# One stream of key tiles in a cross-attention, instead of a scores part and two weighted-sum parts for each batch

## The chip, the cores and the metric
One core of a Trainium2 chip runs the kernel in one launch. The metric is the device time of that launch in microseconds (us), as the median of several executions. The trace comes from one further execution under the hardware profiler.

## The reference, cut to what matters
The block is a perceiver layer: cross-attention with a layer norm, a 16-head causal self-attention in bf16, and a feed-forward net with fake quantisation. Only the cross-attention changes. With 8 batches, 64 queries, 1601 keys, 512 features, 16 heads of 64:

```python
q = (layernorm(x) @ w_q).reshape(B, SQ, 16, 64)
k, v = jnp.split(context @ w_kv, 2, axis=-1)           # context: (8, 1601, 512)
scores = jnp.einsum('bqhd,bkhd->bhqk', q * SCALE, k)
attn = jax.nn.softmax(scores, axis=-1)
out = jnp.einsum('bhqk,bkhd->bqhd', attn, v).reshape(B, SQ, 1024)
x1 = x + (out @ w_out + b_out) * tanh(gate)            # then self-attention and feed-forward
```

The kernel multiplies w_k into the queries ("absorbed" queries, 512 features for each of 1024 head-query columns of a batch), takes scores against the raw context, sums the raw context with the softmax weights, and multiplies by w_v at the end. Each fp32 product is made of three: high by high, high by low, low by high part (`split3`, L98).

## The kernel before, in words
A batch's keys are KT = 13 tiles of 128 rows (the last has 65). Its 1024 columns are two halves of 512; a half of a batch is a unit, 16 units in all. For each (unit, tile) TensorE makes one scores group (`t_scores`, 12 matmuls: 4 feature chunks by 3 products) and one weighted-sum group (`t_pv`, 12 matmuls).

The prologue (L225) makes the absorbed queries. `attention` (L449) then goes by batches, in an order written out by hand for each engine; semaphores tie the engines together. Batches 1 to 6 run in loops.

- Part S of a batch (`pe_part_s` L810): for its 13 tiles, TensorE turns the context tile (`t_tr`, 4 transposes into PSUM bank 3) and makes the scores of both halves into banks 0 to 2. ScalarE copies the turned tile's high part (`a_ct` L521) and the scores (`a_scores` L531); VectorE makes the turned tile's low part (`v_ct` L582) and the running maximum (`v_max` L595).
- Part A (`pe_part_a` L794): the weighted sums of the first half, 13 tiles, into banks 4 to 7. Beside it VectorE and ScalarE make the weights of the second half: subtract the maximum (`v_sub` L611), exponential (`a_exp` L543), high part (`a_phi` L550), low part (`v_plo` L617). They also split the next batch's absorbed queries (`a_aq` L570, `v_aq` L630).
- Part S of the next batch, then part B (`pe_part_b` L819): the weighted sums of the second half, beside it the weights of the next batch's first half.

The natural rows of the context, for the weighted sums, are loaded a second time into a ring of NAT = 4 tiles and split by `a_nat` (L564) and `v_nat` (L624), which runs on VectorE for even k and on GpSimd for odd k. GpSimd also adds the weights up for the softmax denominator (`g_sum` L664), and issues the stores of finished sums (`g_store` L669) and of the quantised feed-forward weights (`g_w_store` L726). The largest absolute weight over the partitions comes from one all-reduce on GpSimd (L1321), for which VectorE waits at once (L706). SP issues the loads.

The maximum and the denominator of a unit go through transposes on TensorE (`t_max_rows` L754, `t_max_cols`, `t_den_rows`, `t_den_cols` L774), VectorE reduces (L600, L634) and ScalarE copies (`a_max` L538, `a_rec` L576); `v_out` (L649) scales the sums.

At the end `cross_pe` (L1154) multiplies the 32 pieces of the sums by w_v, then by w_out; self-attention and feed-forward follow. The order of part B on VectorE, for k in 0 to 12:

```python
v_sub(dve, 2 * b + 2, 0, k + 1, b + 1)
v_nat(dve, b, 1, k + NAT)          # even tiles
v_plo(dve, 2 * b + 2, 0, k)
```

Of the kernel before, what the change touches and what calls it, by code (L numbers as in the profile page):

```python
# [43 lines left out]
NAT = 4  # L44
RAWT = 4
QP = 2 * C
# [15 lines left out]
def nat_slot(half, k):  # L62


    return (k + 3 * half) % NAT


def nat_loads(u_pair, half, k):

    s = nat_slot(half, k)  # L70
    per = sum(nat_slot(h, x) == s for h in range(2) for x in range(KT))
    before = sum(nat_slot(h, x) == s for h in range(half + 1) for x in range(KT)
                 if h < half or x <= k)
    return (u_pair * per + before) * 16


def rawt_loads(b, k):

    s = k % RAWT
    per = sum(x % RAWT == s for x in range(KT))  # L80
    return (b * per + k // RAWT + 1) * 16
# [53 lines left out]
def build(nc, A):  # L135
    with ExitStack() as ctx:
# [17 lines left out]
        for name, shape, dt in (  # L154
                ("ident", [P, P], F32), ("ident_bf", [P, P], BF16),
                ("w_amax", [P, 2, HC], F32),
                ("amax", [P, 4], F32),
                ("gmax", [P, 4], F32),
                ("scale", [P, 4], F32), ("inv", [P, 4], F32),
                ("scores", [P, 2, KT, HALF], F32),  # L160
                ("p_hi", [P, KT, HALF], F32R), ("p_lo", [P, KT, HALF], F32R),
                ("aq_hi", [P, C, HQ], F32R), ("aq_lo", [P, C, HQ], F32R),
                ("nat_hi", [P, NAT, D], F32R), ("nat_lo", [P, NAT, D], F32R),
                ("nat_raw", [P, NAT, D], F32),
                ("rawt", [P, RAWT, D], F32),
                ("ct_hi", [P, 2, C, P], F32R), ("ct_lo", [P, 2, C, P], F32R),
                ("aq_raw", [P, 2, HALF], F32),
                ("mx", [P, 2, HALF], F32),
                ("mb", [P, 2, HALF], F32),
                ("acc", [P, 2, HALF], F32),  # L170
                ("rec", [P, HALF], F32),
                ("col", [P, 4, 4], F32),
                ("ostage", [P, C, HALF], F32),
                ("w_out", [P, 2, D], BF16),
                ("stats", [P, RT, 6], F32), ("mv", [P, RT, 2], F32),
                ("var", [P, RT], F32), ("std", [P, 2, RT], F32)):
            M[name] = mem.put(name, shape, dt)
# [4 lines left out]
        M["s_nat"] = [sem(f"nat_loaded{i}") for i in range(NAT)]  # L182
# [42 lines left out]
def prologue(nc, A, sem, mem, M, banks, dram):  # L225
# [40 lines left out]
    with nc.Block() as block:  # L266
# [25 lines left out]
        def _(pool):  # L292
# [10 lines left out]
            for n in range(J * C):  # L303
# [4 lines left out]
                cols = slice(2 * SQ * j, 2 * SQ * (j + 1))  # L308
                pool.tensor_copy(M["aq_hi"][:, c, cols], src).then_inc(s_b0, 1)
                pool.wait_ge(s_b0, 2 * n + 1)  # L310
                pool.tensor_tensor(M["aq_lo"][:, c, cols], src, M["aq_hi"][:, c, cols], ALU.subtract).then_inc(s_b0, 1)
# [137 lines left out]
def attention(nc, A, sem, mem, M, banks, dram):  # L449
# [7 lines left out]
    s_aq = [sem(f"aq_loaded{i}") for i in range(2)]  # L457
    s_tr, s_ct_hi, s_ct_lo = sem("ctx_transposed"), sem("ct_hi_ready"), sem("ct_lo_ready")
    s_aq_hi, s_aq_lo = sem("aq_hi_ready"), sem("aq_lo_ready")
# [8 lines left out]
    s_wp, s_wdone, s_wst = [sem("w_piece_loaded0"), sem("w_piece_loaded1")], sem("w_piece_done"), [sem("w_piece_stored0"), sem("w_piece_stored1")]  # L468
# [4 lines left out]
    ctx_rows = ctx_dram.rearrange("b s d -> (b s) d")  # L473

    def wait_nat_lo(eng, u, k):

        per = KT // 2 + (k % 2 == 0)
        eng.wait_ge(s_nlo[k % 2], per * u + k // 2 + 1)

    def wait_nat_slot(eng, b, half, k):  # L480

        if k >= NAT:
            wait_nat_lo(eng, 2 * b + half, k - NAT)
        else:
            was = [x for x in range(KT) if nat_slot(1 - half, x) == nat_slot(half, k)][-1]
            wait_nat_lo(eng, 2 * b + half - 1, was)

    def aq_pieces(k, first):

        return [i for i in ((2 * k, 2 * k + 1) if first else (k - 1,)) if 0 <= i < QP]  # L490

    FILL = [4, 6, 9, 12]


    def load_rawt(sp, b, k, first=False):
        if k >= RAWT:
            sp.wait_ge(s_tr, b * KT + k - RAWT + 1)
        elif not first:
            sp.wait_ge(s_tr, b * KT)
        sp.dma_start(rawt[0:kr(k), k % RAWT, :], ctx_dram[b, k * P:k * P + kr(k), :]).then_inc(s_rawt[k % RAWT], 16)  # L500

    def load_nat(sp, b, half, k, free=False):
        if not free:
            wait_nat_slot(sp, b, half, k)
        s, row = nat_slot(half, k), b * SK + k * P
        sp.dma_start(nat_raw[0:kr(k), s, :], ctx_rows[bass.ds(row, kr(k)), :]).then_inc(s_nat[s], 16)


    def load_aq(sp, b, i, first=False):
        if not (first and i < 2):  # L510
            sp.wait_ge(s_aq_lo, (b - 1) * QP + i - 1)
        c, half = i // 2, i % 2
        sp.dma_start(aq_raw[:, i % 2, :], absorbed_dram[b - 1, :, c, half * HALF:(half + 1) * HALF]).then_inc(s_aq[i % 2], 16)


    def a_ct(act, b, k):
        act.wait_ge(s_tr, b * KT + k + 1)
        if k >= 2:
            act.wait_ge(s_sc, 2 * KT * b + 2 * (k - 1))
        r = kr(k)  # L520
        act.activation(ct_hi[:, k % 2, :, 0:r], banks[3][:, :].rearrange("p (c n) -> p c n", c=C)[:, :, 0:r],  # L521
                       ACT.Copy).then_inc(s_ct_hi, 1)

    def a_scores(act, b, k, half, first=False):
        n = 2 * k + half
        act.wait_ge(s_sc, 2 * KT * b + n + 1)
        if not first:
            act.wait_ge(s_plo, KT * (2 * (b - 1) + half) + k + 1)
            act.wait_ge(s_sum, (KT - 1) * (2 * (b - 1) + half) + max(k, 1))
        r = kr(k)  # L530
        act.activation(scores[0:r, half, k, :], banks[n % 3][0:r, :], ACT.Copy).then_inc(s_out, 1)  # L531

    def a_max(act, b, first=False):
        for half in range(2):
            act.wait_ge(s_mb, 2 * b + half + 1)
            if not first:
                act.wait_ge(s_sub, KT * (2 * (b - 1) + half + 1))
# [81 lines left out]
    def v_nat(dve, b, half, k, engine=0):  # L619
        if k % 2 != engine:  # L620
            return
# [1281 lines left out]
```

## Time and profile before
| what | us |
|---|---|
| median of three executions (1707.48 to 1710.52) | 1709.02 |
| span of the profiled execution, first to last instruction | 1701.2 |
| TensorE busy | 1497.4 (88%) |
| VectorE busy | 1134.6 (67%) |
| ScalarE busy | 740.2 (44%) |
| GpSimd busy | 623.3 (37%) |
| first scores matmul begins | 99.6 |
| last weighted-sum matmul begins | 1477.0 |

The profiled execution is known by its span; the median lies 7.8 us above it. Busy shares are means over stages, so the tables by window say more than the table above. PE is TensorE's matmuls, PEld its weight loads, DVE VectorE, ACT ScalarE, POOL GpSimd.

### The profile page before, as it was taken

The numbers are of one execution on the slowest core, as the hardware profiler recorded it, in microseconds if no ns is written. First come the engines' busy times: TensorE is split into PE (matmuls) and PEld (weight loads), VectorE is DVE, ScalarE is ACT, GpSimd is POOL, SyncE is SP. The second block draws the span as 40 slices with busy tenths as digits, with TensorE's granted clock in tenths as the row PEclk, the third lists the DMA queues.
The fourth block names the chain that finished last, engine by engine and source line by source line (L and its number), as shares of the span: only waits on it lengthen the run. The fifth ranks groups of instructions, "written<-read, shape, count | busy, mean of one in ns | idle before, by whom it ended". The sixth has DMA issues, their size and how long they took to land. (4 is left out here: it accounts for less than half of the span.)

```text
span 1701.2 us, 22665 instructions
## 1 busy us (share of the span) xinstructions
PE 1497.4 (88%) x6882; PEld 1171.7 (69%) x6882; DVE 1134.6 (67%) x1445; ACT 740.2 (44%) x1256; POOL 623.3 (37%) x461
## 2 busy tenths in 40 slices
PE   5999778998999899989998998799989998987548
PEld 4878556776877687768776876587768776766233
DVE  5533784389539943994399447965995499474876
ACT  3422453255325532553355333532553255374555
POOL 3310441066107600850085007521751187251520
PEclk9999888999999999999999999899999998999768
DMA  5751222134313431343044314343344325687000
GB/s 171 221 146 47 75 90 56 35 103 133 105 41 109 127 106 39 109 135 106 31 123 125 102 38 126 109 136 103 109 133 142 96 78 177 216 313 165 3 1 25
DMA packets 112934, 182.96 MB, mean 108 GB/s; under 512 B 11448, under 2 KB 44728, under 8 KB 112848
## 3 DMA queue, kind: packets, MB, share of 16 engines
q1 hardware_dynamic: 104272, 158.44, 29.5%
q0 software_dynamic: 8576, 23.60, 4.9%
q8 instruction: 27, 0.44, 0.1%
q14 instruction: 59, 0.48, 0.1%
HBM read 147.92 MB, written 36.70 MB: 109 GB/s over the span
## 5 line engine op out<-in xcount | busy, mean ns | idle before, releaser
L100 PE MATMUL psum<-p_hi,nat_hi 128*128 128x512 f32 (+1 forms) x832 | 344.9, 415 | 67.3 <-DVE nat_lo L624 38.5
L624 POOL TENSOR_TENSOR nat_lo<-nat_raw,nat_hi 128x512 fp32r<-128x512 f32 x96 | 148.4, 1546 | 593.0 <-ACT nat_hi L564 592.2
L100 PE MATMUL psum<-aq_hi,ct_hi 128*128 128x512 f32 (+1 forms) x832 | 337.2, 405 | 24.6 <-DVE ct_lo L582 24.6
L664 POOL TENSOR_TENSOR acc<-scores,acc 128x512 f32<-128x512 f32 (+1 forms) x176 | 315.2, 1791 | 112.8 <-ACT scores L543 106.7
L102 PE MATMUL psum<-p_hi,nat_lo 128*128 128x512 f32 (+1 forms) x832 | 333.2, 400 | 0.0
L101 PE MATMUL psum<-p_lo,nat_hi 128*128 128x512 f32 (+1 forms) x832 | 333.0, 400 | 0.0
L102 PE MATMUL psum<-aq_hi,ct_lo 128*128 128x512 f32 (+1 forms) x832 | 327.9, 394 | 0.0
L101 PE MATMUL psum<-aq_lo,ct_hi 128*128 128x512 f32 (+1 forms) x832 | 326.8, 393 | 0.0
L531 ACT ACTIVATE scores<-psum 128x512 f32<-128x512 f32 (+1 forms) x208 | 124.2, 597 | 422.4 <-PE psum L102 422.4
L100 PEld LDWEIGHTS psum<-p_hi,nat_hi 128*128 128x128 f32 (+1 forms) x832 | 160.9, 193 | 127.1 <-DVE nat_lo L624 36.7
L617 DVE TENSOR_TENSOR p_lo<-scores,p_hi 128x512 fp32r<-128x512 f32 (+1 forms) x208 | 226.0, 1089 | 24.7 <-ACT p_hi L550 24.7
L611 DVE TENSOR_TENSOR scores<-scores,mb 128x512 f32<-128x512 f32 (+1 forms) x208 | 207.5, 1004 | 37.7 <-ACT mb L538 37.2
L543 ACT ACTIVATE scores<-scores 128x512 f32<-128x512 f32 (+1 forms) x208 | 130.4, 627 | 224.5 <-DVE scores L611 222.9
L595 DVE TENSOR_TENSOR mx<-scores,mx 128x512 f32<-128x512 f32 (+1 forms) x176 | 120.9, 687 | 153.9 <-ACT scores L531 153.7
L100 PEld LDWEIGHTS psum<-aq_hi,ct_hi 128*128 128x128 f32 (+1 forms) x832 | 154.3, 185 | 62.8 <-DVE ct_lo L582 16.4
L102 PEld LDWEIGHTS psum<-p_hi,nat_lo 128*128 128x128 f32 (+1 forms) x832 | 160.9, 193 | 36.2
L582 DVE TENSOR_TENSOR ct_lo<-psum,ct_hi 128x512 fp32r<-128x512 f32 (+1 forms) x104 | 69.7, 670 | 173.6 <-ACT ct_hi L521 173.6
L101 PEld LDWEIGHTS psum<-p_lo,nat_hi 128*128 128x128 f32 (+1 forms) x832 | 161.5, 194 | 30.8
L102 PEld LDWEIGHTS psum<-aq_hi,ct_lo 128*128 128x128 f32 (+1 forms) x832 | 153.8, 185 | 38.4
L101 PEld LDWEIGHTS psum<-aq_lo,ct_hi 128*128 128x128 f32 (+1 forms) x832 | 154.5, 186 | 33.9
L564 ACT ACTIVATE nat_hi<-nat_raw 128x512 fp32r<-128x512 f32 (+1 forms) x208 | 128.6, 620 | 75.2 <-DMA nat_raw<-in_ctx 58.0
L550 ACT ACTIVATE p_hi<-scores 128x512 fp32r<-128x512 f32 (+1 forms) x208 | 128.7, 619 | 2.0
(222 smaller groups left out, 1694.2 us busy)
## 6 DMA issues: line engine op xcount, KB each, us to landing
nat_raw<-in_ctx SPq DMA_DIRECT2D x192, 256.0 KB, 3.1
rawt<-in_ctx SPq DMA_DIRECT2D x96, 256.0 KB, 3.5
ctx_sums<-ostage POOLq DMA_DIRECT2D x16, 1024.0 KB, 6.8
aq_raw<-in_L_ffn_w SPq DMA_DIRECT2D x64, 256.0 KB, 3.4
scores<-ctx_sums SPq DMA_DIRECT2D x32, 512.0 KB, 6.7
absorbed_q<-stage SPq DMA_DIRECT2D x32, 448.0 KB, 4.3
aq_raw<-absorbed_q SPq DMA_DIRECT2D x56, 256.0 KB, 3.1
w_quantised<-w_out POOLq DMA_DIRECT2D x32, 128.0 KB, 3.7
```

What stands on the lines that cost most here:

```text
L100: mm(out, wh, xh, start=first, stop=False)
L101: mm(out, wh, xl, start=False, stop=False)
L102: return mm(out, wl, xh, start=False, stop=last)
L531: act.activation(scores[0:r, half, k, :], banks[n % 3][0:r, :], ACT.Copy).then_inc(s_out, 1)
L543: act.activation(scores[0:r, half, k, :], scores[0:r, half, k, :], ACT.Exp).then_inc(s_exp, 1)
L550: act.activation(p_hi[0:r, k, :], scores[0:r, half, k, :], ACT.Copy).then_inc(s_phi, 1)
L564: act.activation(nat_hi[0:r, s, :], nat_raw[0:r, s, :], ACT.Copy).then_inc(s_nhi, 1)
L595: dve.tensor_tensor(mx[0:r, half, :], scores[0:r, half, k, :], before, ALU.max).then_inc(s_mx, 1)
L611: dve.tensor_tensor(scores[0:r, half, k, :], scores[0:r, half, k, :], mb[0:r, half, :], ALU.subtract).then_inc(s_sub, 1)
L617: dve.tensor_tensor(p_lo[0:r, k, :], scores[0:r, half, k, :], p_hi[0:r, k, :], ALU.subtract).then_inc(s_plo, 1)
L624: dve.tensor_tensor(nat_lo[0:r, s, :], nat_raw[0:r, s, :], nat_hi[0:r, s, :], ALU.subtract).then_inc(s_nlo[k % 2], 1)
L664: pool.tensor_tensor(acc[0:r, half, :], scores[0:r, half, k, :], before, ALU.add).then_inc(s_sum, 1)
```

## The change: what it does, and the diff
The 208 (unit, tile) pairs become one stream. For TensorE a slot g holds the scores of tile n = g + 17 and the weighted sums of tile g; in slots -17 to -1 there are scores alone, in slots 191 to 207 weighted sums alone. Where tile n + 2 belongs to a first half, its context tile is turned in the slot; both parts of the 13 turned tiles stay in memory for the second half. Scores lie in a ring of 17 tiles, weights and natural rows in rings of 3. Scores alternate between PSUM banks 0 and 1, turned tiles use bank 2, the transposes of maximum and denominator bank 3, weighted sums banks 4 to 7. Each unit has its own maximum and its own absorbed-query half (4 pieces, double buffered). GpSimd makes the natural low parts of odd tiles of the stream. All stores move from GpSimd's queue to SP's. The feed-forward weight pieces are spread over the units, four each, and the scales are waited for some five slots after the tile's all-reduce. The loops are gone. The last w_v split and three pieces of sums are moved into the last slots. Buffers are laid out anew, which moves those of the prologue and of the self-attention too.

```diff
-NAT = 4
+LEAD = 4
+AHEAD = KT + LEAD
+TILES = UNITS * KT
+SCORES = KT + LEAD
+PTILES = 3
+NATS = 3
...
+    def pe_slot(pe, g):
+        n = g + AHEAD
+        if exists(n):
+            t_scores(pe, n)
+        if turned(n + 2):
+            t_tr(pe, ctx_tile(n + 2))
+        if n % KT == 0 and 0 < n <= TILES:
+            t_max_rows(pe, n // KT - 1)
+        if g >= 0 and g % KT == KT - 1:
+            t_den_rows(pe, g // KT)
+        if g >= 0:
+            t_pv(pe, g)
+        if n % KT == 0 and 0 < n <= TILES:
+            t_max_cols(pe, n // KT - 1)
+        if g >= 0 and g % KT == KT - 1:
+            t_den_cols(pe, g // KT)
+
+    def act_slot(act, g):
+        n = g + AHEAD
+        if n % KT == 1 and KT < n <= TILES + 1:
+            a_max(act, n // KT - 1)
+        if g > 0 and g % KT == 0:
+            a_rec(act, g // KT - 1)
+        if exists(g + 2):
+            a_exp(act, g + 2)
+        if exists(g + 1):
+            a_phi(act, g + 1)
+        if exists(g + 2):
+            a_nat(act, g + 2)
+        if piece_at(n) and piece_at(n)[1] < 4:
+            a_aq(act, *piece_at(n))
+        if exists(n):
+            a_scores(act, n)
+        if turned(n + 2):
+            a_ct(act, ctx_tile(n + 2))
+
+    def dve_slot(dve, g):
+        n = g + AHEAD
+        if g > 0 and g % KT == 0:
+            v_out(dve, g // KT - 1)
+        if exists(g + 2):
+            v_sub(dve, g + 2)
+        if exists(g + 1):
+            v_plo(dve, g + 1)
+        if exists(g + 2) and g % 2 == 0:
+            v_nat(dve, g + 2)
+        if piece_at(n):
...
+        if n == KT * (UNITS // 2) + 4:
+            v_w_scales(dve)
+        if n % KT == 0 and 0 < n <= TILES:
+            v_mcol(dve, n // KT - 1)
+        if exists(n) and n % KT:
+            v_max(dve, n)
+        if turned(n + 2):
+            v_ct(dve, ctx_tile(n + 2))
+        if g >= 0 and g % KT == KT - 1:
+            v_den(dve, g // KT)
+
+    def sp_slot(sp, g):
+        n = g + AHEAD
...
+        if exists(g + 4):
+            load_nat(sp, g + 4)
+        if turned(n + 5):
+            load_rawt(sp, ctx_tile(n + 5))
+        if piece_at(n + 1):
+            load_piece(sp, *piece_at(n + 1))
+        if piece_at(n - 1) and piece_at(n - 1)[0] >= UNITS // 2 and piece_at(n - 1)[1] >= 4:
+            store_w(sp, *piece_at(n - 1))
+        if g > KT and g % KT == 1:
+            store_sums(sp, g // KT - 1)
...
     def cross_act(act):
+        for n in range(EARLY):
+            piece_high(act, n)
+        act_slot(act, TILES)
...
     def cross_pe(pe):
-        pe.wait_ge(s_rec, UNITS)
+        pe.wait_ge(s_out, TILES)
...
         def _(pool):
+            for n in range(TILES):
+                if n % KT:
+                    g_sum(pool, n)
+                if n % 2 == 0 and exists(n + 1):
+                    v_nat(pool, n + 1)
+                if n == WSCALE_TILE:
+                    pool.wait_ge(s_wamax, 1)
+                    pool.partition_all_reduce(M["gmax"][:, 0:2], M["amax"][:, 0:2], P, bass.bass_isa.ReduceOp.max).then_inc(s_wgmax, 1)
             cross_pool(pool)
...
         def _(pe):
-            t_tr(pe, 0, 0)
-            pe_part_s(pe, 0, first=True)
-            t_max_rows(pe, 0)
-            t_max_cols(pe, 0)
-            pe_part_a(pe, 0, first=True)
-            pe_part_s(pe, 1)
-            pe_part_b(pe, 0)
-            with pe.Fori(1, NB - 1) as b:
-                pe_part_a(pe, b)
-                pe_part_s(pe, b + 1)
-                pe_part_b(pe, b)
-            pe_part_a(pe, NB - 1, last=True)
-            pe_part_b(pe, NB - 1, last=True)
+            for m in range(2):
+                t_tr(pe, m)
+            for g in SLOTS:
+                pe_slot(pe, g)
             cross_pe(pe)
```

Waits of the new steps that matter: `t_scores(n)` needs the copy of scores n - 2; `t_tr` needs the low part of the tile turned before; `t_pv(g)` needs both low parts of tile g; `a_phi(g)` needs `t_pv(g - 3)`; `a_nat(g)` needs `t_pv(g - 3)`; `a_scores(n)` needs the weights' low part and the sum of tile n - 17; `a_max` needs all subtractions of the unit before; `g_sum(g)` needs `a_exp(g)`.

## Rows read from the trace of the kernel before
**Rows 1.** The profile's page: the span, and busy time of each engine.
```profile
span 1701.2 us, 22665 instructions
PE 1497.4 (88%) x6882; PEld 1171.7 (69%) x6882; DVE 1134.6 (67%) x1445; ACT 740.2 (44%) x1256; POOL 623.3 (37%) x461
```
**Rows 2.** Windows of the stages: length; busy of PE, PEld, DVE, ACT, POOL; clock; DMA.
```profile
99.60:177.80 78.20, 78.18 (x360) 62.82 (x360) 22.91 (x35) 20.60 (x37) 0.00 (x0) 0.98 0.20 62
...
189.10:245.60 56.50, 44.91 (x169) 34.90 (x170) 51.67 (x54) 31.62 (x56) 31.44 (x22) 0.86 0.24 75
...
1438.00:1477.40 39.40, 39.40 (x165) 32.32 (x166) 17.24 (x19) 12.00 (x18) 13.41 (x8) 0.92 0.71 239
1477.40:1534.50 57.10, 46.75 (x193) 36.49 (x192) 45.58 (x43) 40.75 (x48) 26.08 (x16) 0.97 0.84 282
1534.50:1701.20 166.70, 108.55 (x690) 67.25 (x690) 115.52 (x195) 84.45 (x112) 36.21 (x32) 0.76 0.18 46
```
**Rows 3.** Windows of one batch: parts S, A and B, and the batch.
```profile
759.50:837.00 77.50, 77.16 (x361) 62.10 (x362) 36.24 (x54) 25.18 (x46) 7.55 (x6) 1.00 0.25 82
837.00:881.00 44.00, 40.66 (x187) 32.55 (x187) 35.09 (x38) 21.83 (x40) 25.81 (x14) 1.00 0.24 71
881.00:925.00 44.00, 38.88 (x162) 29.61 (x161) 41.17 (x45) 22.50 (x41) 29.42 (x19) 0.96 0.48 145
...
759.50:926.80 167.30, 156.70 (x708) 124.26 (x708) 113.71 (x138) 71.31 (x130) 63.91 (x39) 0.99 0.32 97
```
**Rows 4.** Waits in 837 to 925 us: us in total, times, longest.
```profile
ACT scores L543 <- DVE scores L611: 24.5, 15, 4.2
```
**Rows 5.** Timeline of PE in part B: start, us, instruction.
```profile
1085.29 0.39 PE L101 MATMUL psum<-p_lo,nat_hi 128*128 128x512 f32 x1
...
1086.88 0.39 PE L102 MATMUL psum<-p_hi,nat_lo 128*128 128x512 f32 x1
1087.11 0.60 PE L737 MATMUL psum<-ident,rawt 128*128 128x128 f32 x4
1087.46 0.48 PE L100 MATMUL psum<-p_hi,nat_hi 128*128 128x512 f32 x1
1087.78 0.39 PE L101 MATMUL psum<-p_lo,nat_hi 128*128 128x512 f32 x1
```
**Rows 6.** Timeline of DVE in part A.
```profile
850.38 0.69 DVE L611 TENSOR_TENSOR scores<-scores,mb 128x512 f32<-128x512 f32 x1
851.25 1.52 DVE L617 TENSOR_TENSOR p_lo<-scores,p_hi 128x512 fp32r<-128x512 f32 x1 [0.19 <-ACT p_hi L550]
852.69 1.77 DVE L611 TENSOR_TENSOR scores<-scores,mb 128x512 f32<-128x512 f32 x1
...
856.09 1.77 DVE L617 TENSOR_TENSOR p_lo<-scores,p_hi 128x512 fp32r<-128x512 f32 x1
```
**Rows 7.** Timeline of POOL in the same stretch.
```profile
852.18 1.74 POOL L664 TENSOR_TENSOR acc<-scores 128x512 f32<-128x512 f32 x1
...
855.73 1.59 POOL L624 TENSOR_TENSOR nat_lo<-nat_raw,nat_hi 128x512 fp32r<-128x512 f32 x1
```
**Rows 8.** By source line, whole span: ns, shortest/median/longest.
```profile
L664 POOL TENSOR_TENSOR acc<-scores,acc x176: 1263/1621/4638, 191.4 to 1437.4; 128x512 f32<-128x512 f32 x160, 65x512 f32<-65x512 f32 x16
L595 DVE TENSOR_TENSOR mx<-scores,mx x176: 680/689/694, 117.6 to 1351.4; 128x512 f32<-128x512 f32 x160, 65x512 f32<-65x512 f32 x16
L649 DVE TENSOR_TENSOR ostage<-psum,rec x64: 670/673/693, 261.0 to 1480.9; 128x512 f32<-128x512 f32 x64
```
**Rows 9.** Groups by line in 837 to 925 us, ACT: busy, mean ns, idle before.
```profile
L543 ACT ACTIVATE scores<-scores 128x512 f32<-128x512 f32 x23 | 14.4, 626 | 23.1 <-DVE scores L611 23.0
L550 ACT ACTIVATE p_hi<-scores 128x512 fp32r<-128x512 f32 x22 | 13.5, 615 | 0.0
```
**Rows 10.** Waits, whole span: the all-reduce, and the sums' last store.
```profile
DVE scale L706 <- POOL gmax L1321: 9.1, 1, 9.1
...
POOL p_lo L1121 <- DMA ctx_sums<-ostage: 8.2, 1, 8.2
```

More of the change, by code:

```diff
@@ L59, in kr, with where, ctx_tile, piece_number @@
     return min(P, SK - k * P)
[L62 to L81, printed above, removed]
+def where(n):
+    return n // KT // 2, n // KT % 2, n % KT
+def ctx_tile(n):
+    b, _, k = where(n)
+    return b * KT + k
+def piece_number(v, i):
+    return i - 4 if v == 0 else 4 + 8 * (v - 1) + (i if v < UNITS - 1 else i - 4)
 class Chain:
@@ L492, in attention @@
[L492 to L506, printed above, removed]
@@ L509, in load_aq, with load_rawt @@
[L509 to L519, printed above, removed]
+    MISC, TURN = 3, 2
+    def load_rawt(sp, m):
+        b, k = m // KT, m % KT
+        sp.wait_ge(s_tr, m - RAWT + 1)
+        sp.dma_start(rawt[0:kr(k), m % RAWT, :], ctx_dram[b, k * P:k * P + kr(k), :]).then_inc(s_rawt[m % RAWT], 16)
@@ L522, in a_ct @@
                        ACT.Copy).then_inc(s_ct_hi, 1)
[L524 to L529, printed above, removed]
-        r = kr(k)
[L531 to L537, printed above, removed]
-            act.activation(mb[:, half, :], banks[5 + 2 * half][:, :], ACT.Copy).then_inc(s_mb_out, 1)
@@ L647, in v_out @@
         for c in range(C):
-            bank = BANKS_B[c] if half else 4 + c
-            dve.tensor_tensor(ostage[:, c, :], banks[bank][:, :], rec[:, :], ALU.mult).then_inc(s_o, 1)
-            if between and c == 0:
-                between(dve)
-    def g_sum(pool, u, half, k, first=False):
-        r = kr(k)
-        pool.wait_ge(s_exp, KT * u + k + 1)
-        if k == 1:
-            if not first:
-                pool.wait_ge(s_db, u - 1)
-            before = scores[:, half, 0, :]
-        else:
-            pool.wait_ge(s_sum, (KT - 1) * u + k - 1)
-            before = acc[0:r, half, :]
-        pool.tensor_tensor(acc[0:r, half, :], scores[0:r, half, k, :], before, ALU.add).then_inc(s_sum, 1)
@@ new lines, in attention @@
+    (wv_hi, wv_lo), _ = mem.run(mem.offset["aq_hi"], (("wv_hi", [P, C, INNER], F32R), ("wv_lo", [P, C, INNER], F32R)))
+    wo_hi, wo_lo = (t[:, :, :].rearrange("p c n -> p (c n)").rearrange("p (j d) -> p j d", j=J) for t in (wv_hi, wv_lo))
+    (at_hi, at_lo), _ = mem.run(mem.offset["scores"], (("at_hi", [P, J, HALF], F32R), ("at_lo", [P, J, HALF], F32R)))
+    early, _ = mem.run(spare, [(f"sums_{part}{i}", [P, PC], F32R) for part in ("hi", "lo") for i in range(EARLY)])
+    late, _ = mem.run(mem.offset["p_hi"], [(f"sums_{part}{i}", [P, PC], F32R) for part in ("hi", "lo") for i in range(EARLY, SPLITS)])
@@ L1060, in cross_sp @@
                          ).then_inc(s_wo[i], 16)
[L1061 to L1062 removed]
+        for s in s_wst:
+            sp.wait_ge(s, 16 * HC)
         for n in (N - 2, N - 1):
```

895 lines of the change are left out of this document (329 added, 566 removed).

## The prediction
> **What bounds the kernel now.** I read the page first. TensorE is busy for 88% of a span of 1701.2 us, VectorE 67%, ScalarE 44%, GpSimd 37% [rows 1]. A busy share says nothing of waits of 0.1 us, nor of a half-rate clock, so I went to windows by stage. The cross-attention's batches run from 99.6 to 1477.4 us; the product with w_v takes 57.1 us after that and everything later 166.7 [rows 2]. Within one steady batch part S has TensorE busy for 77.16 of 77.5 us, while parts A and B have it busy for 40.66 and 38.88 of 44.0 [rows 3]. VectorE shows the reverse: 36.2 of 77.5 in S, 41.2 of 44 in B. So S is bound by TensorE, A and B by the making of weights, and each leaves the other's engine idle.
>
> What TensorE needs by itself comes from the timeline: eight matmul steps from 1085.29 us to 1087.11, where transposes begin, 0.2275 each [rows 5], so 2.73 us for a group of 12 and 71.0 for the 312 of a part S. The other 6.5 us of S are 13 groups of four transposes, 0.50 each; the timeline agrees, as a group there puts the second matmul behind it at 1087.78 where two steps lead to 1087.33 (0.45) [rows 5]. A batch needs 624 × 0.2275 + 13 × 0.50 + 8 × 0.50 (maximum and denominator) = 152.5 us and takes 167.3 [rows 3]: 14.8 us idle in each of about seven batches, and more in the first and last part, where there are no scores to put beside the sums: 56.5 us in the first part A at a clock of 0.86 [rows 2], against 35.5 for its 156 matmuls.
>
> Why A and B need 44 us for 13 tiles (3.38 a tile): VectorE's operations on two SBUF tiles take 0.69 us alone, but 1.77 beside GpSimd, and two steps of VectorE there, from 852.69 to 856.09, take 3.40 [rows 6], against GpSimd's 1.59 to 1.74 [rows 7], whose shortest is 1.26 [rows 8]. They go in turn: one operation of each is 1.70 us. A tile of part B has 1.38 GpSimd operations (12/13 of a sum, 6/13 of a low part) and 2.54 such VectorE operations: 1.38 × 1.70 + 1.16 × 0.68 = 3.1, with the scaling of the sums and the denominator 3.4. That is the row.
>
> **The change part by part.** *Slots -17 to -1.* 17 scores groups (46.4 us), 13 turned tiles (6.5) and some 2 us for the first unit's maximum, whose reduce and copy have no sums beside them: slot 0 begins at 99.6 + 54.9 = 154.5. Today the first sums begin at 189.1 [rows 2].
>
> *Slots 0 to 190.* TensorE: 191 × 24 × 0.2275 = 1042.9, 91 turned tiles × 0.50 = 45.5, 58 groups for maxima and denominators × 0.50 = 29: 1117.4 us, or 5.85 a slot.
>
> Can the others keep up? VectorE has per slot 3.73 operations on two SBUF tiles (subtraction 1, weights' low part 1, natural low part 0.5, maximum 0.92, absorbed low part 0.31) and GpSimd 1.42 (0.92 + 0.5). In turn: 1.42 × 1.70 + 2.31 × 0.68 = 4.0. Reads from PSUM (turned tile 0.5, scaling 0.31, reductions 0.15) add 0.96 × 0.68 = 0.65, as they take 0.67 whether GpSimd works or not [rows 8]; the feed-forward weight pieces, 0.31 operations to find the largest and 0.62 to quantise, add some 0.25. That is 4.9 us of 5.85. ScalarE has 4.8 operations (exponential, high parts of weights and natural rows, scores, half a turned tile, 0.31 absorbed pieces) of 0.62 [rows 9], 3.0 us. A new stall stands beside it: VectorE issues the subtraction of tile g + 2, then the low part of tile g + 1, and ScalarE does the exponential of g + 2 before the high part of g + 1. So VectorE stands for 0.63 + 0.62 us [rows 9] in every slot, with the natural low part, the absorbed pieces, the maximum and the turned tile queued behind it. GpSimd's operations fall into that time, so it is between free (4.9) and wholly added (6.15). I take TensorE's own pace plus 0.1 us a slot, 20 us, because weights are ready a slot before TensorE wants them, scores have two banks, and no row shows this chain beside part S. The running maximum is the term with no row: it never met a GpSimd operation for its length (689 median, 694 longest [rows 8]), so its price lies between 0.68 and 1.70; above I priced it like the others.
>
> The Trainium skill's page "SBUF — State Buffer", section "Who interferes with whom", says that a VectorE instruction with two SBUF inputs contends with a GpSimd one that reads SBUF, and one with a single SBUF input outside the two-port modes does not. By it the maximum falls under the lock and the turned tile and the scaling do not, which is how I counted; the 0.67 of the scaling [rows 8] agrees with its second half.
>
> *Moved waits.* The all-reduce costs VectorE 9.1 us today [rows 10]; in the stream VectorE asks some five slots (29 us) later. GpSimd itself is held there for at least those 9.1, against a lead of two slots (11.7): some 2 us at most, inside the 20. Stores on SP's queue stand behind loads that wait for the low part of tile g + 1; SP works four slots (23 us) ahead for natural rows, so I count nothing for it. The denominator's last transposes can wait for VectorE by up to 1 us a unit, also inside the 20. Between units the sums of four banks are scaled while 3.2 us of scores and transposes run, which covers 4 × 0.67 us.
>
> *Slots 191 to 207.* No scores left, so TensorE needs 46.4 us, but weights come at the pace of today's A and B: 17 × 3.38 = 57.5, plus four low parts of w_v, 62 in all. Below, 17 tiles at the 39.4 us per 13 of the last part B [rows 2] are 51; above, at the first part A's 56.5 they are 74.
>
> *Behind the stream.* Three pieces are split ahead, but the fourth stands behind the last scaling on VectorE, and GpSimd's first piece still waits for the last store (8.2 us now [rows 10]). I take 2 us of 57.1 (0 to 8). Prologue, self-attention and feed-forward change addresses alone: 166.7 stays.
>
> *Sum.* 154.5 + 1117.4 + 20 + 62 = 1353.9 for the end of the sums, against 1477.4. Then 55.1 and 166.7: 1575.7 of span, 125.5 less. The span of the profiled execution is 7.8 us under the median of the runs, so 1584 us. With every bound at its low end, 154.5 + 1117.4 + 51 + 49.1 + 166.7 + 7.8 = 1546.5; with the slot at 6.15 plus 0.1 for unit ends (6.25), 154.5 + 1194 + 66 + 57 + 166.7 + 7.8 = 1646.
>
> **The rivals.**
> - *The VectorE–ScalarE loop paces the stream at 6.25 us a slot*: 1646 us. For it: ScalarE's exponential already waits 24.5 us in 88 for the subtraction [rows 4], and VectorE now gets maxima as well. Against it: those waits exist since GpSimd and VectorE take turns, and much of that turn can fall into the new stall.
> - *Slower than before: the same loop with its handovers*. Each pass goes VectorE, ScalarE, VectorE three or four times, and one handover costs 0.19 us in the timeline [rows 6]. With 0.65 us of them on top of 6.25, a slot is 6.9: 154.5 + 1318 + 66 + 57 + 166.7 + 7.8 = 1770 us. It decides from 6.58 us a slot on, where the sum is 1709. Against it: parts A and B have the same handovers and come out at the sum without them.
> - *The stream does not overlap*: a wait in each engine's fixed order keeps today's 14.8 us idle per batch. Over 191 slots (7.35 batches) that is 109 in place of 20: 1673 us.
> - *The clock falls*. Part B, with TensorE idle for 5.1 of 44 us, had a granted clock of 0.96, part S 1.00 [rows 3]. If the whole stream ran at 0.96, 1117.4 / 0.96 adds 47: 1631 us. The Trainium skill's page "TensorE: Matmul & The Clock Gate", section "A second HAM failure mode: psum-queue depth-cycling", reports such a fall in a kernel that cycles through PSUM banks with small idles between groups. Part S cycles through three banks at full clock, which speaks against it here.
>
> **How the numbers follow.** The forecast, TensorE's pace and little more, has 0.63; its own range is 1550 to 1620. The loop at 6.25 has 0.17, the clock 0.05, no overlap 0.05, the slow loop 0.10. The time is the likeliest case's, 1584. The range 1550 to 1655 holds most of the first three. What a measurement of this kernel can tell from no change is about 0.2%, 3.4 us. Faster by more than that: the first four cases less the rim of the fourth, 0.88; within it 0.02, where the loop happens to fall near 6.58; slower 0.10.
>
> **What would show it.** Right: in a window of 26 slots in the middle TensorE busy for over 97% at a clock of 1.00, 152 to 156 us long; the first weighted sum near 154 us, the last near 1354; the last 17 tiles at some 3.5 us each. VectorE's maxima between 0.7 and 1.8 us. Wrong: a middle batch of 160 us and more, with TensorE waiting for the weights' low part or for the copy of scores; then the loop is the bound. Scores waiting for a turned tile would be a chain that I put inside the slack; waits on loads, a DMA queue that I called early enough. A granted clock under 0.98 there means the fourth rival.

## The result, and the profile after

The changed kernel takes 1592.99 us (median of four executions, 1588.9 to 1593.41), the one before 1708.25 beside it: a ratio of 0.932, 95% interval 0.930 to 0.934. The forecast was 1584, its range 1550 to 1655.

The first two lines of the changed kernel's page answer to [rows 1]: TensorE is busy for 92% of the span, not 88%, with the same 6882 matmuls.
```profile
span 1586.8 us, 19703 instructions
PE 1462.4 (92%) x6882; PEld 1163.1 (73%) x6882; DVE 1093.9 (69%) x1437; ACT 725.0 (46%) x1256; POOL 514.9 (32%) x421
```
The windows by stage answer to [rows 2]: slots -17 to -1, slots 0 to 190, slots 191 to 207, the product with w_v, and the rest. The columns are length; busy of PE, PEld, DVE, ACT, POOL (instructions in brackets); granted clock; DMA.
```profile
101.30:156.60 55.30, 54.05 (x259) 43.84 (x258) 23.04 (x37) 19.31 (x34) 0.00 (x0) 0.97 0.28 91
156.60:1291.40 1134.80, 1117.65 (x5178) 909.17 (x5176) 804.88 (x1025) 507.65 (x941) 384.68 (x275) 1.00 0.32 106
1291.40:1369.40 78.00, 59.58 (x224) 45.49 (x222) 49.92 (x56) 33.30 (x55) 33.93 (x22) 0.87 0.44 153
1369.40:1425.30 55.90, 48.18 (x197) 37.70 (x196) 45.46 (x43) 39.28 (x48) 24.43 (x14) 0.94 0.82 297
1425.30:1586.80 161.50, 107.08 (x690) 65.42 (x690) 115.46 (x195) 84.62 (x112) 36.52 (x34) 0.75 0.19 46
```
In the stream, TensorE is idle for 17 of 1134.8 us, at the full 2.4 GHz for nearly all of it. The time from the first scores to the end of the sums was 1377.8 us [rows 2] and is 1268.1. The stages behind it take 6.4 less, and the start is 1.7 later: the span is 114.4 us shorter.

Two stretches of 26 slots answer to the batch of 167.3 us [rows 3], one before the feed-forward weights are quantised (from 710 us on), one across that point.
```profile
313.80:467.40 153.60, 151.87 (x709) 123.95 (x708) 106.53 (x138) 69.93 (x129) 51.29 (x37) 1.00 0.32 106
621.00:778.50 157.50, 153.92 (x710) 124.83 (x709) 110.56 (x145) 69.56 (x129) 53.65 (x38) 0.99 0.32 107
```
The groups by line, from 314 to 1244 us, have busy, mean ns of one, and the idle time ahead of them with what ended it.
```profile
L682 POOL TENSOR_TENSOR acc<-scores,acc 128x512 f32<-128x512 f32 (+1 forms) x132 | 196.2, 1486 | 161.5 <-ACT scores L543 154.1 <-issue 6.7
L609 DVE TENSOR_TENSOR p_lo<-scores,p_hi 128x512 fp32r<-128x512 f32 (+1 forms) x156 | 153.2, 982 | 207.9 <-ACT p_hi L550 207.9
L602 DVE TENSOR_TENSOR scores<-scores,mb 128x512 f32<-128x512 f32 (+1 forms) x156 | 128.6, 824 | 0.0
L590 DVE TENSOR_TENSOR mx<-scores,mx 128x512 f32<-128x512 f32 (+1 forms) x132 | 119.6, 906 | 21.7 <-ACT scores L532 21.7
```
VectorE waits 207.9 us for ScalarE's high part, 156 times, 1.33 each: the new stall. (Below, an engine "stands" while it waits for another.) The maximum takes 0.91 us, no longer the 0.69 of [rows 8]. The waits of TensorE itself in that stretch are two small rows (us in total, times, longest):
```profile
PE psum L692 <- DVE ct_lo L576: 9.9, 14, 1.2
PE psum L735 <- DVE acc L630: 4.4, 6, 1.6
```

### The profile page after: what moved, and what is told of

Its sections match the earlier page's. It is cut to its first block and busy times, and to the rows that moved or that the text cites. A ratio compares the mean times of both kernels' runs of the same rounds, so it can differ in the third digit from the quotient of the medians.

```text
span 1586.8 us, 19703 instructions
## 1 busy us (share of the span) xinstructions
PE 1462.4 (92%) x6882; PEld 1163.1 (73%) x6882; DVE 1093.9 (69%) x1437; ACT 725.0 (46%) x1256; POOL 514.9 (32%) x421
## 5 line engine op out<-in xcount | busy, mean ns | idle before, releaser
L609 DVE TENSOR_TENSOR p_lo<-scores,p_hi 128x512 fp32r<-128x512 f32 (+1 forms) x208 | 205.6, 989 | 273.4 <-ACT p_hi L550 273.4
L98 PE MATMUL psum<-p_hi,nat_hi 128*128 128x512 f32 (+1 forms) x832 | 339.1, 408 | 16.2 <-DVE p_lo L609 14.6
L615 POOL TENSOR_TENSOR nat_lo<-nat_raw,nat_hi 128x512 fp32r<-128x512 f32 (+1 forms) x104 | 135.3, 1301 | 620.4 <-ACT nat_hi L557 620.4
L98 PE MATMUL psum<-aq_hi,ct_hi 128*128 128x512 f32 (+1 forms) x832 | 330.1, 397 | 0.0
L682 POOL TENSOR_TENSOR acc<-scores,acc 128x512 f32<-128x512 f32 (+1 forms) x176 | 263.2, 1496 | 202.2 <-ACT scores L543 194.7
L100 PE MATMUL psum<-p_hi,nat_lo 128*128 128x512 f32 (+1 forms) x832 | 328.6, 395 | 0.0
L99 PE MATMUL psum<-p_lo,nat_hi 128*128 128x512 f32 (+1 forms) x832 | 327.4, 394 | 0.0
L590 DVE TENSOR_TENSOR mx<-scores,mx 128x512 f32<-128x512 f32 (+1 forms) x176 | 158.9, 903 | 45.5 <-ACT scores L532 45.5
L602 DVE TENSOR_TENSOR scores<-scores,mb 128x512 f32<-128x512 f32 (+1 forms) x208 | 177.4, 853 | 0.0
L615 DVE TENSOR_TENSOR nat_lo<-nat_raw,nat_hi 128x512 fp32r<-128x512 f32 (+1 forms) x104 | 76.1, 731 | 1.2 <-ACT nat_hi L557 1.2
```

Of the source, the lines that this page charges most:

```text
L98: mm(out, wh, xh, start=first, stop=False)
L99: mm(out, wh, xl, start=False, stop=False)
L100: return mm(out, wl, xh, start=False, stop=last)
L590: dve.tensor_tensor(mx[0:r, :], scores[0:r, n % SCORES, :], before, ALU.max).then_inc(s_mx, 1)
L602: dve.tensor_tensor(scores[0:r, n % SCORES, :], scores[0:r, n % SCORES, :], mb[0:r, :], ALU.subtract).then_inc(s_sub, 1)
L609: dve.tensor_tensor(p_lo[0:r, n % PTILES, :], scores[0:r, n % SCORES, :], p_hi[0:r, n % PTILES, :], ALU.subtract).then_inc(s_plo, 1)
```

## The experiments

Three questions were open. Is TensorE's pace all that the stream has, or does the VectorE–ScalarE loop reach it? What does the new stall cost? And what does GpSimd's half of the natural low parts bring? Times are compared as ratios to the kernel before, run beside each; the changed kernel's is 0.9319 (0.9301 to 0.9337).

**The high part before the next exponential.** Only the order in `act_slot` changes.
```diff
-        if exists(g + 2):
-            a_exp(act, g + 2)
         if exists(g + 1):
             a_phi(act, g + 1)
+        if exists(g + 2):
+            a_exp(act, g + 2)
```


> ScalarE takes the high part of tile g + 1 before the exponential of tile g + 2, so VectorE no longer stands 1.3 us a slot for both. Theory 1 (TensorE paces the slots with scores, the chain of VectorE and ScalarE paces the last 17 tiles): the stream from 156 to 1291 us stays within 5 us of its 1135, the last 17 tiles fall from 81 us to 62 (3.4 a tile, what parts A and B took), 1574 us in all (1568 to 1580). Rival (the chain paces many slots of the stream as well, and its wait costs there too): 1560 or less. Rival (the taking in turn of GpSimd and VectorE sets the last 17 tiles, the wait only moves): 1590 and more.

Measured: 1565.56 us, ratio 0.9153 (0.9134 to 0.9172), 27 us less. The windows of its stream and tail, then the weights' and the natural low part in 314 to 1244 us:
```profile
156.30:1273.50 1117.20, 1110.97 (x5176) 908.18 (x5175) 743.89 (x1026) 525.41 (x943) 371.41 (x275) 1.00 0.36 108
1273.50:1340.30 66.80, 55.26 (x223) 42.20 (x222) 49.59 (x54) 32.13 (x53) 33.73 (x22) 0.92 0.52 175
```
```profile
L609 DVE TENSOR_TENSOR p_lo<-scores,p_hi 128x512 fp32r<-128x512 f32 (+1 forms) x159 | 108.5, 683 | 27.6 <-ACT p_hi L550 27.6
L615 DVE TENSOR_TENSOR nat_lo<-nat_raw,nat_hi 128x512 fp32r<-128x512 f32 (+1 forms) x80 | 97.9, 1223 | 54.4 <-ACT nat_hi L557 54.4
```
The stall falls from 207.9 to 27.6 us (54.4 of a new, smaller one at the natural rows); the stream loses 17.6 us, the tail 11.2. The time lies between the first theory (1568 to 1580) and the rival by which the chain paces many slots of the stream too (1560 or less); the stream, which by the theory would move by 5 us at most, speaks for the rival. So the chain did cost time in the stream as well, though TensorE seemed to be the bound. This run doesn't tell how much of that is the standing: VectorE's own work in the stream fell too, from 804.9 to 743.9 us, since GpSimd now meets other instructions of it (the weights' low part takes 0.68 us in place of 0.98). The next pair of kernels tells them apart.

**Two of the three products**, in scores and weighted sums: TensorE's slot falls to about 4 us, and the pace of the others shows. Once as it is, once with the order above.
```diff
+def split2(mm, out, wh, wl, xh, xl, first, last):
+    mm(out, wh, xh, start=first, stop=False)
+    return mm(out, wh, xl, start=False, stop=last)
...
-            ins = split3(pe.matmul, banks[n % 2][0:r, :], ct_hi[:, k, c, 0:r], ct_lo[:, k, c, 0:r],
+            ins = split2(pe.matmul, banks[n % 2][0:r, :], ct_hi[:, k, c, 0:r], ct_lo[:, k, c, 0:r],
...
-            ins = split3(pe.matmul, banks[4 + c], nat_hi[0:r, s, w], nat_lo[0:r, s, w],
+            ins = split2(pe.matmul, banks[4 + c], nat_hi[0:r, s, w], nat_lo[0:r, s, w],
```


> Scores and weighted sums leave out the third product (low by high), so TensorE needs 4.1 us a slot in place of 5.9, and all other engines keep their work: the pace is that of the others. Theory 1: VectorE's 4.2 us of work and 1.3 us of standing make 5.5 a slot, the stream 1050 us in place of 1135, 1495 us in all (1470 to 1530). Rival (the chain is as long as TensorE's slot): the stream hardly moves, 1575 and more. Rival (the standing is only cover, without TensorE the chain shortens to its busy time): 4.3 a slot, 1290.

> Third product left out as in the run before, and the high part before the exponential. Theory 1: without its 1.3 us of standing VectorE's pace is 4.3 to 4.6 a slot, the stream 850 us, the last 17 tiles 62, 1300 us in all (1270 to 1350). Rival (GpSimd and VectorE in turn set the pace, not the wait): no more than 40 us under the run with the third product left out alone.

Measured: 1556.87 and 1428.87 us, one execution each. A window of 26 slots before the quantising, of the first and then of the second kernel:
```profile
293.90:442.30 148.40, 118.35 (x503) 91.34 (x501) 108.68 (x136) 68.58 (x129) 53.18 (x37) 0.93 0.36 109
```
```profile
413.00:547.40 134.40, 113.36 (x503) 88.11 (x501) 108.56 (x136) 68.46 (x129) 53.73 (x37) 0.94 0.38 121
```
In these two stretches VectorE's waits are these (us in total, times, longest; the largest of four, then of six):
```profile
DVE p_lo L615 <- ACT p_hi L556: 33.1, 26, 2.0
DVE ostage L645 <- ACT rec L575: 3.8, 2, 1.9
```
```profile
DVE nat_lo L621 <- ACT nat_hi L563: 7.8, 13, 0.6
DVE mx L596 <- ACT scores L538: 6.4, 8, 1.1
```
A third of TensorE's products taken away brings the stretch from 153.6 to 148.4 us only: the loop by itself needs 5.71 us a slot, hardly under TensorE's. VectorE's work and waits fill it: 108.7 us of work, 33.1 of the stall and 6.4 of other waits, all for ScalarE. With the stall gone the loop needs 5.17: the work is the same (108.6), the stall falls by 30.6, and other waits come up by 16.8, to 25.7 in all, so 0.54 us a slot are gained of the 1.27 that VectorE stood. The granted clock was 0.93 and 0.94 in these stretches, not 1.00, but little of the pace can hang on it: VectorE waits for TensorE for 0.9 us at most; ScalarE waits for it for 13.2 and 12.0 us, nearly all at the ends of units.

Neither first theory's time came out. The first kernel's had the right terms (4.2 of work and 1.3 of standing a slot) and lacked the other waits. Its rival, a loop as long as TensorE's slot, is the nearest but had 1575 us and more, 18 too much. For the second the first theory had no other waits at all (4.3 to 4.6 a slot); the rival of a small gain from the order had it at 40 us at most, and it is 128 us.

**All natural low parts on VectorE**, as if the second half of the change were undone.
```diff
-        if exists(g + 2) and g % 2 == 0:
+        if exists(g + 2):
             v_nat(dve, g + 2)
...
-                if n % 2 == 0 and exists(n + 1):
-                    v_nat(pool, n + 1)
```


> All natural low parts on VectorE: 104 operations of 0.68 us more there, 104 of 1.30 us less on GpSimd. Theory 1 (VectorE stands for 1.3 us of a slot and does not pace it): the stream within 5 us, 1593 in all (1586 to 1602), with VectorE's sums of waiting for GpSimd falling by as much as it gains. Rival (the division with GpSimd is worth VectorE's time, 104 x 0.68 = 71 us): 1640 and more.

Measured: 1570.52 us, 0.917 (0.915 to 0.9191). Neither theory had that: GpSimd's share of the work does not help, it costs 22 us. VectorE is even busier (107.35 us of a stretch of 151.9) and the stream is 4 us above what TensorE turns out to need (1109.6, below). Its window of the stream, and its groups by line in 314 to 1244 us, to be read beside those of the changed kernel:
```profile
155.90:1269.70 1113.80, 1111.34 (x5178) 908.26 (x5176) 792.10 (x1121) 511.93 (x943) 232.53 (x180) 1.00 0.36 109
```
```profile
L609 DVE TENSOR_TENSOR p_lo<-scores,p_hi 128x512 fp32r<-128x512 f32 (+1 forms) x160 | 209.4, 1309 | 214.3 <-ACT p_hi L550 214.3
L602 DVE TENSOR_TENSOR scores<-scores,mb 128x512 f32<-128x512 f32 (+1 forms) x160 | 109.3, 683 | 0.0
L590 DVE TENSOR_TENSOR mx<-scores,mx 128x512 f32<-128x512 f32 (+1 forms) x136 | 92.9, 683 | 20.2 <-ACT scores L532 20.1
```
VectorE stands as long as before. GpSimd, though, now always meets the same instruction, the weights' low part (1.31 us); subtraction and maximum are down to 0.68.

**Both edits, and the weight pieces last.** The two edits above together; then also with VectorE's weight pieces behind the turned tile's low part in `dve_slot`.
```diff
         if turned(n + 2):
             v_ct(dve, ctx_tile(n + 2))
+        if piece_at(n) and piece_at(n)[1] >= 4:
+            v, i = piece_at(n)
+            (v_w_max if v < UNITS // 2 else v_w_quantise)(dve, v, i)
```

> Both edits that helped: ScalarE makes the high part before the next exponential, and VectorE makes all the natural low parts. Theory 1 (both take length from one chain, and each alone already brought the stream to TensorE's 5.85 us a slot, so that they can't add there): lead 55, stream 1112 to 1115, and only the tail gets shorter by both, 66.8 - (78.0 - 72.4) = 61 us; cross and rest as with VectorE's parts, 59.7 + 167.4: span 1557 and 1556 to 1562 us in all. Theory 2 (they take different losses, and their gains add): 1592.99 - 27.4 - 22.5 = 1543 us. Theory 3 (with all of the natural parts VectorE's 4.5 us a slot is what bounds it, and the order in ScalarE adds nothing): 1570.

> As the kernel with both edits, and VectorE's pieces of the other branch's weights (maxima, quantising) stand behind the low part of the turned context tile in its slot, in place of ahead of it. Theory 1 (the few units in which TensorE still waits for that low part are those with such a piece; it waited 6 to 8 us for it in the stream of the changed kernel, and 1 to 2 with one of the edits): a gain of 0 to 3 us beside the kernel with both edits, within what can be told apart. Theory 2 (the pieces push the low part of the weights, which now comes later): a loss of 3 to 10 us.

Measured: 1553.67 us, 0.9094 (0.9073 to 0.9116), and 1554.94, 0.9103 (0.9082 to 0.9124). The first theory of each comes nearest (the former is 2 us under its range): the gains don't add, and the place of the pieces makes no difference. The stream and the tail of the former:
```profile
157.60:1267.20 1109.60, 1109.60 (x5178) 909.07 (x5176) 776.87 (x1122) 526.69 (x943) 231.19 (x180) 1.00 0.35 109
1267.20:1329.40 62.20, 53.33 (x224) 40.71 (x222) 48.89 (x62) 32.18 (x53) 17.90 (x14) 0.95 0.56 188
```
TensorE is busy for all of the stream: 1109.6 us is what it needs, and the changed kernel was 25 above it. This is the best version, 39 us under the changed kernel.

**All natural low parts on GpSimd**, the other way, and **the pace with VectorE's** (the kernel with two products, and VectorE making all natural low parts).

```diff
-        if exists(g + 2) and g % 2 == 0:
-            v_nat(dve, g + 2)
...
-                if n % 2 == 0 and exists(n + 1):
+                if n == 0:
+                    v_nat(pool, 0)
+                if exists(n + 1):
                     v_nat(pool, n + 1)
```


> GpSimd makes the natural low parts of all tiles, VectorE of none (its busy time falls by 104 x 0.73 = 76 us, GpSimd's grows by 104 x 1.3 = 135). Theory 1 (each part on GpSimd lengthens VectorE's and ScalarE's instructions beside it, and that is what halving the parts saved): taking away 104 parts from GpSimd saved 21 us of stream and 6 of tail, adding 104 costs about the same, stream 1150 to 1165, time 1610 to 1625 us. Theory 2 (what counts is how much VectorE has in a slot: with no natural parts its slot is 0.37 us shorter, the stream falls to TensorE's floor of 1114 to 1117 as well): 1565 to 1575. No effect at all, 1593, would mean that only the uneven pairs of tiles cost.

> Scores and weighted sums with two of their three products (the third, low by high, is left out), so that TensorE's slot is 4 us and the pace is that of the other engines; and VectorE makes all the natural low parts. To be set against the kernel with two products alone, 1556.87 us and 5.7 to 5.8 us a slot. Theory 1 (VectorE is in a closed loop with ScalarE: its busy time of a slot, 116.2 / 26 = 4.47 us, and its standing of 1.25 us for the high part make the pace, 5.72): 148.7 us for 26 slots, time 1535 to 1557. Theory 2 (what GpSimd's parts cost, they cost the chain directly, its pace falls by more than the 0.1 us that TensorE's floor lets one see): 5.3 to 5.5 a slot, 1470 to 1500.

Measured: 1635.39 us, 0.9573 (0.9549 to 0.9596), 42 over the changed kernel where 17 to 32 were expected; and 1493.38 (one execution) with 143.2 us for 26 slots, 5.51 a slot: the second theory, by which GpSimd's parts lengthen the loop itself, gave 1470 to 1500 and 5.3 to 5.5.

**GpSimd's sum before its natural low part.** In the changed kernel GpSimd's queue holds a sum behind a natural low part that waits for ScalarE. Its timeline, for a tile whose exponential ran from 402.69 to 403.32 us:
```profile
404.45 1.30 POOL L615 TENSOR_TENSOR nat_lo<-nat_raw,nat_hi 128x512 fp32r<-128x512 f32 x1 [5.33 <-ACT nat_hi L557]
405.69 1.76 POOL L682 TENSOR_TENSOR acc<-scores,acc 128x512 f32<-128x512 f32 x1
```
The sum is 2.4 us late and runs beside VectorE's maximum and subtraction; the natural low part, at 404.45, already meets a maximum:
```profile
405.08 1.21 DVE L590 TENSOR_TENSOR mx<-scores,mx 128x512 f32<-128x512 f32 x1
406.22 0.68 DVE L576 TENSOR_TENSOR ct_lo<-psum,ct_hi 128x512 fp32r<-128x512 f32 x1
406.82 1.18 DVE L602 TENSOR_TENSOR scores<-scores,mb 128x512 f32<-128x512 f32 x1
```
The edit, tried with the change's division, with ScalarE's order as well, with two products, and with all parts on GpSimd (there without the test for odd n):
```diff
                     g_sum(pool, n)
-                if n % 2 == 0 and exists(n + 1):
-                    v_nat(pool, n + 1)
+                if n % 2 == 1:
+                    v_nat(pool, n)
```


> GpSimd makes the same instructions, but of an odd tile the sum of its exponentials comes ahead of its natural low part, not behind it. Theory 1 (the order: in the changed kernel the sum, ready at the end of the exponential, is held in GpSimd's queue by a natural low part that waits for ScalarE's high part, and then runs beside the maximum and the subtraction of VectorE, 1.2 us each in place of 0.68, from which the next exponential follows; with the sum first it runs beside the low part of the weights, from which nothing in the slot follows): the stream falls from 1134.8 to TensorE's floor, 1112 to 1117, time 1568 to 1575, as with VectorE's own parts. Theory 2 (the count: each GpSimd instruction costs VectorE some 0.5 us wherever it runs): 1588 to 1598, no change.

> GpSimd's sums ahead of its natural low parts, and ScalarE's high part ahead of the next exponential. Theory 1 (the stream stands at TensorE's floor with the one as with the other, and in the tail VectorE has 0.37 us a tile less than where it makes all the natural parts): stream 1110 to 1113, tail 58 to 63, time 1550 to 1556, the same as with VectorE's own parts (1553.67). Theory 2 (GpSimd's 52 us of 153 in place of 31 lengthen VectorE's instructions by 5 to 10 us in each stretch, and it shows at the ends of the units): 1560 to 1566, as with ScalarE's order alone.

> Scores and weighted sums with two of their three products (the third, low by high, is left out), which uncovers the pace of the other engines, and GpSimd's sums ahead of its natural low parts. To be set against 1556.87 us (5.70 us a slot, GpSimd in the change's order) and 1493.38 us (5.51, all natural parts on VectorE). Theory 1 (the order is what VectorE's parts did away with): 5.4 to 5.55 a slot, 1470 to 1505 us. Theory 2 (the count): 5.65 to 5.75, 1545 to 1560.

> GpSimd makes the natural low parts of all tiles, each behind the sum of its tile. To be set against 1635.39 us with each part ahead of the next tile's sum. Theory 1 (the order): the loss of 42 us against the changed kernel goes for the most part, 1570 to 1600. Theory 2 (the count): 1620 to 1640.

Measured: 1580.21 us, 0.9236 (0.9203 to 0.9269); 1564.23, 0.9139 (0.9109 to 0.9169); 1540.46 (one execution; 146.9 us for 26 slots, 5.65 a slot); 1599.75, 0.9351 (0.9321 to 0.9381). So both theories have a share: of the 22 us that VectorE's parts save, the order alone gives 13; of the loss with all parts on GpSimd it gives back 36 of 42, although GpSimd then works 74 of 153 us in place of 51. With two products the pace falls by 0.06 us only, nearer to the theory of the count. Beside ScalarE's new order it brings nothing, as the second theory had it (0.9139 against 0.9153): there the stream is already near TensorE's pace (1116.1 against 1117.2 us). VectorE's parts beside that order give 0.9094, so in either order GpSimd's share of the natural low parts costs time. With the sums first (and the change's order in ScalarE) the sum meets the weights' low part, and the subtraction is short again:
```profile
402.81 1.30 POOL L682 TENSOR_TENSOR acc<-scores,acc 128x512 f32<-128x512 f32 x1 [4.29 <-ACT scores L543]
404.06 1.75 POOL L615 TENSOR_TENSOR nat_lo<-nat_raw,nat_hi 128x512 fp32r<-128x512 f32 x1
```
```profile
403.28 1.37 DVE L609 TENSOR_TENSOR p_lo<-scores,p_hi 128x512 fp32r<-128x512 f32 x1 [1.22 <-ACT p_hi L550]
405.18 1.18 DVE L590 TENSOR_TENSOR mx<-scores,mx 128x512 f32<-128x512 f32 x1
406.88 0.67 DVE L602 TENSOR_TENSOR scores<-scores,mb 128x512 f32<-128x512 f32 x1
```
What is left of the difference lies in three places. Up to slot 181 the changed kernel takes 20.3 us more than the one with VectorE's parts: 5.5 in slots 0 to 77 (461.6 against 456.1), 4.9 in slots 78 to 103, which hold the all-reduce (157.4 against 152.5), and 9.9 in slots 104 to 181, where weights are quantised (465.5 against 455.6). With the sums first 1.5, 3.7 and 3.5 of them are left (457.6, 156.2 and 459.1). The two quantising instructions by line (shortest/median/longest ns), in the changed kernel and with the sums first:
```profile
L664 DVE TENSOR_SCALAR aq_raw<-aq_raw,inv x32: 472/1000/1535, 710.0 to 1269.9; 128x512 f32<-128x512 f32 x32
L668 DVE TENSOR_SCALAR w_out<-aq_raw x32: 426/911/1402, 710.5 to 1270.4; 128x512 bf16<-128x512 f32 x32
```
```profile
L664 DVE TENSOR_SCALAR aq_raw<-aq_raw,inv x32: 472/990/1518, 707.5 to 1259.1; 128x512 f32<-128x512 f32 x32
L668 DVE TENSOR_SCALAR w_out<-aq_raw x32: 426/427/429, 708.0 to 1259.6; 128x512 bf16<-128x512 f32 x32
```

The multiplication and the rounding take 0.47 and 0.43 us alone and 1.53 and 1.40 beside GpSimd. In the changed kernel half of each pay that, with the sums first half of the multiplications, with VectorE's parts none, with all parts on GpSimd all. Slots 104 to 181 against slots 0 to 77 of the same kernel, as many slots, take 3.9 us more in the changed kernel, 1.5 more with the sums first, and 0.5 less with VectorE's parts. That goes together, but no run took only these two instructions out of GpSimd's way, so their share of the 8.7 us left is not shown; by this comparison it is the smaller part.

## Why the prediction was right, and where it was not

By the prediction's own terms, the span came out as 1575.7 + 2.1 (slot 0 at 156.6, not 154.5) - 2.6 (stream 1134.8, not 1137.4) + 16.0 (tail 78.0, not 62) + 0.8 (w_v) - 5.2 (rest) = 1586.8 us, and the median lies 6.2 above it, not 7.8.

- *TensorE's pace of the stream, 1117.4.* The mechanism held: the trace names hardly a wait of TensorE, the granted clock is 1.00, and where nothing else holds it, it needs 1109.6 us. Its work was priced 7.8 us too high (1117.4 less 1109.6).
- *The allowance of 20 us for the loop.* It is 25 (1134.8 less 1109.6); this error of 5 us and the last one of 8 cancel in the main, which is luck. The reason given, that weights are ready a slot early, was only half of it: the loop's own pace of 5.71 us a slot lies two thirds of the way from "free" (4.9) to "wholly added" (6.15), 0.1 under TensorE's 5.81. Where weights are quantised it is even the slower of the two. There the kernel with two products has, for slots 104 to 129 and 130 to 155,
```profile
748.10:900.80 152.70, 117.10 (x502) 90.13 (x501) 113.30 (x144) 68.47 (x129) 52.08 (x37) 0.94 0.36 113
900.80:1054.40 153.60, 117.79 (x503) 90.85 (x501) 113.33 (x144) 68.59 (x129) 52.12 (x37) 0.92 0.36 113
```
  that is 5.87 and 5.91 a slot, while the best version, at TensorE's pace, takes 151.4 and 151.5 us. So whatever lengthened a VectorE instruction showed at once: 27 us by the order in ScalarE, 22 by GpSimd's parts, and not their sum (the two together bring 39), since both end near TensorE's pace. That the loop came out beside TensorE's pace, and not nearer to 6.15, no term of the prediction said; that was luck too.
- *The feed-forward pieces at 0.25 us a slot.* Mis-sized: 0.62 instructions of 0.96 us (the medians 1.00 and 0.91) are 0.6 in the quantising units. I had them at their length alone.
- *The maximum between 0.68 and 1.70.* 0.91.
- *The all-reduce, some 2 us at most.* A little more, at most 3.8: the 26 slots with it (78 to 103) take 157.4 us against 153.6 in the 26 before, and the first four quantised pieces are among them. The trace shows nothing else on GpSimd for 12.8 us, from 671.05 to 683.83 (at least 9.1 were counted), and ScalarE's copy of a scores tile waits for the sum behind it:
```profile
POOL acc L682 <- issue: 6.7, 1, 6.7
ACT scores L532 <- POOL acc L682: 2.3, 1, 2.3
```
- *The tail at 3.38 us a tile.* This step failed, by 16 us. The rate was carried over from parts A and B, where ScalarE made the high part ahead of the next exponential and VectorE stood for 0.19 us [rows 6]; the stream's order, which I had read and priced for slots 0 to 190, holds in the tail too. VectorE there:
```profile
1313.94 0.69 DVE L609 TENSOR_TENSOR p_lo<-scores,p_hi 128x512 fp32r<-128x512 f32 x1 [1.21 <-ACT p_hi L550]
1314.55 1.78 DVE L602 TENSOR_TENSOR scores<-scores,mb 128x512 f32<-128x512 f32 x1
1317.54 0.69 DVE L609 TENSOR_TENSOR p_lo<-scores,p_hi 128x512 fp32r<-128x512 f32 x1 [1.22 <-ACT p_hi L550]
1318.15 1.78 DVE L615 TENSOR_TENSOR nat_lo<-nat_raw,nat_hi 128x512 fp32r<-128x512 f32 x1
1319.85 0.68 DVE L602 TENSOR_TENSOR scores<-scores,mb 128x512 f32<-128x512 f32 x1
1321.75 0.69 DVE L609 TENSOR_TENSOR p_lo<-scores,p_hi 128x512 fp32r<-128x512 f32 x1 [1.22 <-ACT p_hi L550]
```
  It stands for 1.2 us at nearly every tile, and two tiles take 7.8 us here. The groups of the whole tail:
```profile
L609 DVE TENSOR_TENSOR p_lo<-scores,p_hi 128x512 fp32r<-128x512 f32 (+1 forms) x16 | 16.0, 1002 | 19.1 <-ACT p_hi L550 19.1
L946 DVE TENSOR_TENSOR wv_lo<-wv_raw,wv_hi 128x1024 fp32r<-128x1024 f32 x4 | 5.9, 1466 | 3.1 <-ACT wv_hi L942 3.1
```
  The four low parts of w_v cost 9.0 us with their waits, where 4.5 were counted (62 less 57.5); the other 69.0 are 4.1 a tile in place of 3.38. With ScalarE's order turned round the tail is 66.8, and with VectorE's parts as well 62.2, the forecast's size.
- *Behind the stream.* w_v's product and the rest take 217.4 us, 4.4 under the forecast. The kernels made from this one have 220.7 to 227.1 there, the best version 222.2, though their code for those stages is the same, so some of the 4.4 may be this one execution's; what it was is open.

Of the rivals, the loop at 6.25 us a slot named the right mechanism with a size 0.54 too large (0.34 and 0.38 where weights are quantised); its slower form, with 0.65 us of handovers on top, the lost overlap and the fallen clock did not appear in the stream. The part of the change that I had priced as a relief of VectorE, GpSimd's natural parts, was never weighed against leaving them on VectorE; the bounds that I used for taking turns (1.70 for one of each) held it: 0.68 off VectorE, against up to 1.0 back on whatever runs beside GpSimd.

What stays open, besides the quantising: why VectorE waits for another 1.0 us a slot, nearly all of it for ScalarE, where the loop takes 5.17 us.

## What to carry to other kernels

Where two engines' paces lie within a few per cent of each other, price the slower loop with TensorE's work cut down, not from its busy sum: here a VectorE busy for 71% of the stream was part of a loop 2% short of being the bound, and 1% beyond it where weights are quantised. Where one engine hands over and another waits in a fixed order, put the handover's work ahead of the work that nobody waits for, and do it in the tail too. Before giving work to GpSimd beside a busy VectorE, ask what it will then meet there, and whether it will queue behind a wait, ahead of work that is ready: in every pair of kernels with all three products the one with VectorE's parts was the faster, by 22 us, by 10 with the sums first, and by 12 and 11 with ScalarE's order turned round.

## What the runs showed of the hardware that was not expected

An instruction of VectorE with one SBUF operand can be hit as hard as one with two: the quantising multiplication goes from 0.47 to 1.53 us beside GpSimd, the subtraction from 0.68 to 1.2 or 1.78. A reduce is not hit at all, 0.67 to 0.68 us in each of its 32 instructions, among them the one at 404.49 us, which ran beside the natural low part of 404.45:
```profile
L646 DVE TENSOR_REDUCE w_amax<-aq_raw x32: 672/675/680, 120.3 to 646.0; 128x1 f32<-128x512 f32 x32
```
The Trainium skill's page "SBUF — State Buffer", section "Who interferes with whom", has both: copies and operations with a scalar can enter a two-port mode and then contend with GpSimd, a reduce on this chip never does. The rows agree. Its sentence "Issue order, not op shape, decides who blocks" is seen too: with the sums first, GpSimd's instruction takes 1.30 us where it starts while VectorE stands (402.81), and 1.75 where it starts beside VectorE's low part (404.06); that low part, begun behind GpSimd's sum, takes 1.37 in place of 0.68.
